# Cross attention of a two-layer perceiver: the first score pass on two 64-row halves of a 128-row stack, the stabilizer's split on GpSimd, quotients for two heads at a time

## The diff under test

The stack has 128 rows, in two halves of 64 rows. Each half holds rows for three products (first piece by first, second by first, first by second), six mask or position rows, and a few rows of further products, so that all 128 rows together give the second pass the six products as before. In the first pass a unit's two matmuls read different halves: the first 512 keys go by rows 0 to 63 of both stacks, the second 512 by rows 64 to 127 with queries from a new stack q1st, whose upper half holds a copy of the lower half's queries, brought by one DMA per head. The units come in pairs at four positions of TensorE's 16 steps. The greatest is negated and left in SBUF by VectorE, and its split into three pieces is done by four GpSimd operations. The turned rows are copied by ScalarE, and so are the turned output sums, which now lie in a slot of the second pass's PSUM; VectorE divides them for two heads and both batches at once, once in four. The key stack's load has nine DMAs in place of six. In layer 1 the first weight, the rough pieces and the first two query stacks are 128 rows too; rows with no query are filled with zeros.

```diff
-STK = 6 * DH
-CROW = STK
-XROWS = STK + 9
-SROWS = STK + 3
+CROW, Q1ROW, AUXROW, ZROW, HALF = 0, 10, 58, 66, 64
...
-K_PIECES = (0, 0, 0, 1, 1, 2)
-Q_PIECES = (0, 1, 2, 0, 1, 0)
+
+KEY_ROWS = ((3, 2, 0, 7), (10, 0, 0, DH), (26, 0, 0, DH), (42, 1, 0, DH),
+            (64, 2, 14, DH), (67, 2, 7, 14), (74, 0, 0, DH), (90, 0, 0, DH), (106, 1, 0, DH))
+Q_ROWS = ((3, 0, 0, 7), (10, 0, 0, DH), (26, 1, 0, DH), (42, 0, 0, DH),
+          (64, 0, 14, DH), (67, 0, 7, 14), (74, 2, 0, DH), (106, 1, 0, DH))
+ZERO_ROWS = ((CROW, NPIECE), (ZROW, 1), (90, DH), (AUXROW + HALF, 6))
...
     def load_k(self, eng, L, h, m, first=0, last=SK, signal=None):
-        for r, piece in enumerate(K_PIECES):
-            eng.dma_start(self.kst[r * DH:(r + 1) * DH, m, first:last],
-                          self.pr.kd[L][piece, ds(h * DH, DH), (m % B) * SK + first:(m % B) * SK + last]).then_inc(
+        for r, piece, d0, d1 in KEY_ROWS:
+            eng.dma_start(self.kst[r:r + d1 - d0, m, first:last],
+                          self.pr.kd[L][piece, ds(h * DH + d0, d1 - d0),
+                                        (m % B) * SK + first:(m % B) * SK + last]).then_inc(
                 self.k_in[L][m] if signal is None else signal, 16)
...
+    def second_q(self, eng, h, m, b):
+        eng.dma_start(self.q1st[HALF + Q1ROW:P, m, :], self.qall[Q1ROW:HALF, ds(h, 1), b, :].rearrange(
+            "r o q -> r (o q)")).then_inc(self.q1_in[m], 16)
...
-    def c_rows(self, dve, v, g, b):
-
-        link = Chain(dve, self.c_chain, CHAIN * g)
-        dve.wait_ge(self.mx, N1 * g + N1)
-        link(v.tensor_reduce(self.cwhole[:, :], self.top[:, b, :, :], AX, ALU.max))
-        split3_negated(v, link, [self.cp[:, :, k] for k in range(NPIECE)], self.cwhole[:, :], self.crest[:, :])
+    def clear_c(self, dve, v):
+        v.memset(self.cp[:, :, :], 0.0).then_inc(self.c_cleared, 1)
+        v.memset(self.nought[:, :], 0.0).then_inc(self.c_cleared, 1)
+        dve.wait_ge(self.c_cleared, 2)
+
+    def first_c_rows(self, dve, v):
+
+        link = Chain(dve, self.c_first)
+        dve.wait_ge(self.mx, N1)
+        link(v.tensor_reduce(self.cwhole[:, :], self.top[:, 0, :, :], AX, ALU.max, negate=True))
+        split3(v, link, [self.cp[:, :, k] for k in range(NPIECE)], self.cwhole[:, :], self.crest[:, :])
...
         o_sb = pr.sb(st, "o_sb", [P, B, S])
-        rcp = pr.sb(st, "rcp", [P, B, QT])
+        raw = pr.sb(st, "raw", [P, QT, B, H * (DH + 1)])
+        rcp = pr.sb(st, "rcp", [P, QT * B, NBUF // B])
         ps1 = pr.ps(st, "ps1", [P, 2, W1])
         ps2 = pr.ps(st, "ps2", [P, 3, 2, S])
         ps_o_whole = pr.ps(st, "ps_o", [P, 512])[:, :]
         ps_o = ps_o_whole[:, 0:S]
-        ps_c = ps2[0:NPIECE, C_SLOT, 0, 0:P].bitcast(BF16)
-        ps_f = [ps1[:, x, 0:QT * 64].rearrange("p (t d) -> p t d", t=QT) for x in range(2)]
+        ps_c = ps2[:, C_SLOT, 0, 0:P].bitcast(BF16)
+        ps_f = ps2[:, C_SLOT, 1, 0:QT * 64].rearrange("p (t d) -> p t d", t=QT)
...
-        def slot1(m, u):
-
-            return (m + u + 1 + (u >= 6)) % 2
...
                         wait_at(pr, sp, sc2, N2 * (g - NBUF + 1))
+                        buffers.second_q(sp, h, m, b)
                         buffers.keys.load_k(sp, buffers.L, h, m)
...
+                def c_rows(n):
+
+                    pool.wait_ge(c_max, n)
+                    link = Chain(pool, c_steps, C_STEPS * n - C_STEPS)
+                    g = nc.gpsimd
+                    whole, rest, nought = buffers.cwhole[:, :], buffers.crest[:, :], buffers.nought[:, :]
+                    link(g.tensor_tensor(cp[:, :, 0], whole, nought, ALU.add))
+                    link(g.tensor_tensor(rest, whole, cp[:, :, 0], ALU.subtract))
+                    link(g.tensor_tensor(cp[:, :, 1], rest, nought, ALU.add))
+                    link(g.tensor_tensor(cp[:, :, 2], rest, cp[:, :, 1], ALU.subtract))
...
+                        c_rows(g - 2)
                 for m in range(2, NBUF):
                     copy_v(*head_number(NG // NBUF - 1, m))
+                    c_rows(NG - NBUF + m)
...
-                def pass1(g, m, b, u, wait=True, finished=True):
+                def pass1(g, m, u, wait=True):
 
                     if u == 0:
 
                         pe.wait_ge(k_in[m], NK // NBUF * (g - m) + NK + buffers.n_aux)
                         if made_here and isinstance(g, int) and g < FIRST:
-                            pe.wait_ge(q_first[g], 1)
+                            pe.wait_ge(q_first[g], 2)
                             pe.wait_ge(aux_first, 16 * B)
                         else:
                             pe.wait_ge(q_ready, g + 1 - FIRST)
-                    if u == 6:
-                        pe.wait_ge(mx, N1 * g + u)
-                    elif u == 7 and finished:
-                        pe.wait_ge(o_done, 2 * (g - 1))
-                    elif wait:
+                            pe.wait_ge(buffers.q1_in[m], 4 * (g - m) + (16 if m >= (FIRST if made_here else 1) else 0))
+                    if wait:
                         pe.wait_ge(mx, N1 * g + u - 1)
                     qt, c = unit_of(u)
                     if not made_here and c == NC1 - 1 and isinstance(g, int) and g in (1, 3):
                         pe.wait_ge(buffers.keys.tail_in[m], NK)
+                    whole = made_here and isinstance(g, int) and g < FIRST
                     for x in range(W1 // 512):
-                        mm = pe.matmul(ps1[:, slot1(m, u), x * 512:(x + 1) * 512], qst[:, m, qt * P:(qt + 1) * P],
-                                       kst[:, m, c * W1 + x * 512:c * W1 + (x + 1) * 512], start=True, stop=True)
+                        rows = slice(0, P) if whole else slice(x * HALF, (x + 1) * HALF)
+                        queries = q1st if x and not whole else qst
+                        mm = pe.matmul(ps1[:, u % 2, x * 512:(x + 1) * 512], queries[rows, m, qt * P:(qt + 1) * P],
+                                       kst[rows, m, c * W1 + x * 512:c * W1 + (x + 1) * 512], start=True, stop=True)
                     mm.then_inc(sc1, 1)
 
                 def turn_c(g):
 
-                    pe.wait_ge(c_chain, CHAIN * g + CHAIN)
-                    if not (isinstance(g, int) and g == 0):
+                    if isinstance(g, int) and g == 0:
+                        pe.wait_ge(c_first, CHAIN)
+                    else:
+                        pe.wait_ge(c_steps, C_STEPS * g)
                         pe.wait_ge(probs_ready, N2 * (g - 1) + C_AFTER + 1)
                     for qt in range(QT):
                         mm = pe.transpose(ps_c[:, qt * P:(qt + 1) * P], cp[:, qt, :], pr.cb("identb"))
...
-                def finish(g, b, ahead=True):
+                def finish(g, b):
 
                     pe.wait_ge(o_copied, g + 1)
-                    if ahead:
-                        pe.wait_ge(mx, N1 * (g + 2) + 5)
-                    else:
-                        pe.wait_ge(mx, N1 * NG)
-                        pe.wait_ge(o_done, 2 * g)
+                    pe.wait_ge(probs_ready, N2 * g + N2 + (C_AFTER + 1 if not (isinstance(g, int) and g == NG - 1) else 0))
                     for qt in range(QT):
-                        mm = pe.matmul(ps_f[1 - b][:, qt, :], o_sb[:, b, qt * P:(qt + 1) * P], pr.cf("sel4"),
+                        mm = pe.matmul(ps_f[:, qt, :], o_sb[:, b, qt * P:(qt + 1) * P], pr.cf("sel4"),
                                        start=True, stop=True)
                     mm.then_inc(o_turned, 1)
...
-                        if u in SUMS_AT and SUMS_AT.index(u) < NPV - 1:
+                        if u == LAST_SUMS_AT and not first:
+                            pv_group(g - 1, 1 - b, NPV - 1)
+                        if u == LAST_SUMS_AT and first:
+                            for i in range(2, 4):
+                                pass1(g + 1, (m + 1) % NBUF, i)
+                        if u in SUMS_AT:
                             pv_group(g, b, SUMS_AT.index(u), first)
-                        if u == FINISH_AT and not first:
-                            finish(g - 1, 1 - b, ahead=not last)
-                        if u in PASS1_AT and not last:
-                            pass1(g + 1, (m + 1) % NBUF, 1 - b, 2 + PASS1_AT.index(u), finished=not first)
-                        if u in NEXT_AT and not last and place != "last but one":
-                            pass1(g + 2, (m + 2) % NBUF, b, NEXT_AT.index(u))
-                        if u == SUMS_AT[-1] and not first:
-                            pv_group(g - 1, 1 - b, NPV - 1)
+                        if u == TURN_AT and not first:
+                            finish(g - 1, 1 - b)
                         if u == TURN_AT and not last:
                             turn_c(g + 1)
-
-
-
-                SUMS_AT, FINISH_AT, TURN_AT = (6, 11, 13, 0), 7, 14
-                PASS1_AT, NEXT_AT = (0, 1, 2, 5, 9, 10), (11, 15)
+                        if u in PASS1_AT and not last:
+                            for i in range(2):
```

(183 more changed lines are left out.)

39 lines of the change are left out of this document (20 added, 19 removed).

## The computation

```python
q = split_heads(x @ qw + qb)         # B=2, 256 queries, H=16, DH=16
k = split_heads(ctx @ kw + kb)       # B=2, 4096 keys
v = split_heads(ctx @ vw + vb)
scores = einsum('bqhd,bkhd->bhqk', q, k) / sqrt(16)
scores = scores + mask               # layer 1: a relative-position term per head instead
probs = softmax(scores, axis=-1)
out = einsum('bhqk,bkhd->bqhd', probs, v)
```

## Baseline

| | us |
|---|---|
| median of 3 runs | 1697.72 (1696.73 to 1702.26) |
| span of the profiled execution | 1696.4 |
| TensorE matmul busy | 1610.3 (95%) |
| VectorE busy | 1139.9 (67%) |
| ScalarE busy | 861.8 (51%) |
| GpSimd busy | 287.9 (17%) |

### Its profile

How to read it: one execution, slowest core, us unless ns; L and a number is a source line. 1 busy time by engine, 2 the same in 40 slices (tenths; PEclk the granted TensorE clock), 3 DMA queues, 4 the chain that set the end, 5 groups by cost and what they waited for, 6 DMA issues and landing times. The chain is left out here.

```text
span 1696.4 us, 36130 instructions
## 1 busy us (share of the span) xinstructions
PE 1610.3 (95%) x12499; PEld 972.6 (57%) x12509; DVE 1139.9 (67%) x2013; ACT 861.8 (51%) x1784; POOL 287.9 (17%) x372
## 2 busy tenths in 40 slices
PE   9999999999999997998989999889999999989697
PEld 4444444544545444674868999644454454545496
DVE  6777788888888884738553111388888888845621
ACT  3222216777777775742531111257777777765332
POOL 1422220000000001020202444220000000000053
PEclk9999999999999999999989999989999999999898
DMA  6578756434334324300038999753443434204075
GB/s 204 179 204 219 207 164 135 67 56 71 59 62 68 56 38 135 60 1 1 1 132 267 335 309 311 231 94 58 70 61 59 71 56 66 46 1 102 13 219 143
DMA packets 150745, 196.29 MB, mean 116 GB/s; under 512 B 30426, under 2 KB 123964, under 8 KB 144624
## 3 DMA queue, kind: packets, MB, share of 16 engines
q1 hardware_dynamic: 141864, 188.83, 45.3%
q0 software_dynamic: 6720, 4.31, 1.5%
q10 hardware_dynamic: 2064, 1.87, 0.3%
HBM read 156.49 MB, written 41.39 MB: 117 GB/s over the span
## 5 line engine op out<-in xcount | busy, mean ns | idle before, releaser
L1225 ACT ACTIVATE probs<-ps 128x512 f32<-128x512 f32 x1024 | 558.4, 599 | 179.0 <-PE ps L1128 166.6
L1251 DVE TENSOR_REDUCE top<-ps 128x1 f32<-128x1024 f32 x504 | 594.1, 1220 | 61.4 <-PE ps L1107 47.6
L1128 PE MATMUL ps<-qst,kst 105*128 105x256 bf16 x2048 | 353.9, 276 | 7.6 <-DVE qst L1256 2.5
L1107 PE MATMUL ps<-kst,qst 105*128 105x512 bf16 x1008 | 305.0, 385 | 6.6 <-DVE top L1251 4.0
L1128 PEld LDWEIGHTS ps<-qst,kst 105*128 105x128 bf16 x2048 | 170.3, 100 | 228.0 <-ACT probs L1225 87.1
L1142 PE MATMUL ps_o<-probs,vst 128*32 128x256 f32 x4096 | 274.1, 385 | 2.3 <-ACT probs L1225 2.3
L1142 PEld LDWEIGHTS ps_o<-probs,vst 128*32 128x32 f32 x4096 | 106.8, 109 | 113.2 <-issue 50.9
L383 POOL COPY vst<-vall 128x512 f32 (+1 forms) x64 | 39.4, 615 | 697.5 <-PE ps_o L1142 694.4
L2350 PE MATMUL ps_h<-xe,vall 128*128 128x80 f32 x1024 | 149.6, 265 | 0.0
L2350 PEld LDWEIGHTS ps_h<-xe,vall 128*128 128x128 f32 x1024 | 136.4, 191 | 0.1
L1107 PEld LDWEIGHTS ps<-kst,qst 105*128 105x128 bf16 x1008 | 88.5, 98 | 63.5 <-issue 29.5
(11 more groups left out here) (444 smaller groups left out, 2011.4 us busy)
## 6 DMA issues: line engine op xcount, KB each, us to landing
kst<-kd SPq DMA_DIRECT2D x372, 128.0 KB
kd<-probs SPq DMA_DIRECT2D x64, 384.0 KB, 2.9
vall<-in_L_ffn_wg_dram SPq DMA_DIRECT2D x32, 512.0 KB, 6.0
vall<-in_L_ffn_wu_dram SPq DMA_DIRECT2D x32, 512.0 KB, 7.9
vall<-in_L_ffn_wd_dram SPq DMA_DIRECT2D x32, 512.0 KB, 6.1
w<-in_L_ffn_w_dram SPq DMA_DIRECT2D x16, 1024.0 KB, 7.6
vd<-square_weights SPq DMA_DIRECT2D x16, 512.0 KB, 4.1
vall<-vd SPq DMA_DIRECT2D x16, 512.0 KB, 6.2
```

Source lines behind the costliest of these rows:

```text
L1107: mm = pe.matmul(ps1[:, slot1(m, u), x * 512:(x + 1) * 512], qst[:, m, qt * P:(qt + 1) * P], kst[:, m, c * W1 + x * 512:c * W1 + (x + 1) * ...
L1128: mm = pe.matmul(ps2[:, SCORES2[u], x, :], kst[:, m, kt * P:(kt + 1) * P], qst[:, m, :], start=True, stop=True)
L1225: nc.scalar.activation(probs[:, u % SLOTS, :, :], ps2[:, SCORES2[u], :, :], ACT.Exp).then_inc(probs_ready, 1)
L1251: v.tensor_reduce(top[:, b, qt, c:c + 1], ps1[:, slot1(m, u), :], AX, ALU.max).then_inc(mx, 1)
```

## Measured

The edit saved 2.8% of the run time.

| | before | after |
|---|---|---|
| median, us | 1697.93 (1696.73 to 1702.26) | 1650.84 (1644.21 to 1652.9) |
| ratio | 1 | 0.9719 (0.9703 to 0.9735) |
| span of the profiled execution, us | 1696.4 | 1647.7 |

The change takes off about 47 us. The forecast was 90 us less, 1608 us, in a range of 1560 to 1655 us: the direction holds, and a little over half of the size.

A forecast was written before the change was run, and what follows sets the result against it. TensorE was taken to bound cross attention: 12.4 us a head less 1.7 for overlapping halves, 0.25 given back, makes 10.95. Saving 1.45 over 64 heads is 93 us, less some 3 for start loads: 1608 us, range 1560 to 1655.

The forecast's parts named there:

- TensorE sets the pace: In cross attention TensorE bounds the time: busy 59.5 of 60 us, VectorE 52.1, ScalarE 43.1, a head taking 12.4 us.
- The halves run side by side: In the first pass, a unit's two matmuls run at once on disjoint rows of the array, as sum groups share columns.
- They save 1.7 us a head: Overlapping first-pass halves take 1.7 us from TensorE's 12.4 us a head in cross attention, to 10.7 us.
- 4.1 us for four sum groups: TensorE's share of a cross-attention head for four sum groups at 1.07 us each, put at 4.1 us.
- the turning: TensorE's turns in a cross-attention head, taken as 0.9 us of the 1.5 us remaining for turns and waits.
- 0.25 us a head given back to waits: Three nearly level engines wait more for each other in cross attention: 0.25 us a head, giving 10.95 us, 1.45 saved.
- Late GpSimd steps: Risk in the stabilizer's split: halves overlap but GpSimd's four steps come a microsecond late, about 1670 us; no chance of its own.
- Some 3 us for larger start loads: Larger loads at the start cost some 3 us, taken off the 93 us saved over 64 heads.
- The rival: First-pass halves run one after the other, later stabilizer adds 0.4 us waiting a head: about 1722 us; chance of slower 0.08.

## Looking back

### Why the forecast had the direction right and the size too large

**The main cause.** The time fell by 47 us (ratio 0.9719, 0.9703 to 0.9735) mainly because TensorE, which sets the pace of the cross attention, streams the first pass on two half arrays at once. With the first pass put back on all 128 rows, one matmul after the other, the kernel took 1682.4 us: the halves are worth 34 us. The next gain comes from the stabilizer's split on GpSimd: with it put back on VectorE the kernel took 1666.8 us, 18 us more. Four pairs of first-pass units (a unit is 1,024 keys, two matmuls) in place of eight single ones are worth 11 us where all rows are used; the eight places tried are not those of the kernel before. Against this, the zero fills of the new stack by DMA cost 11 us: with a memset in their place the kernel took 1636.4 us. These add up to about 52 us, measured one at a time, each good to 4 or 5 us. The 5 us between that and 47 lie within this. Another run supports the sum: with the halves and the pairs both undone the kernel took 1693.3 us (ratio 0.9982), 3 us under the kernel before, where 18 less 11 would leave 7. The copies on ScalarE, the quotients for two heads and the nine loads of a key stack were not measured alone.

**TensorE sets the pace: right.** It was busy 59.5 of 60 us before, 59.9 after, and time added to its work came out in the kernel: with both matmuls of a unit on the lower 64 rows, which adds eight turns a head to the kernel on all rows, it took 55 us more.

**The halves run side by side: right.** In the trace the two 512-column matmuls of a unit start within 0.01 us of each other (421.94 and 421.94), and a pair follows the last after 0.23 us, where before every single matmul took 0.21.

**They save 1.7 us a head: wrong, and the step that failed.** The forecast took TensorE's work as 3.4 (second pass) + 1.7 (first pass) + 4.1 (sum groups) + 0.9 (turning the rows and the output) = 10.1 us, with nothing for going from the full array to half arrays. Each turn between a full-array and a half-array matmul costs 0.107 us: with both first-pass matmuls on the lower half, so that the array is turned but nothing overlaps, the kernel took 1736.0 us, 55 more than on all rows, over 64 heads and eight turns. That is 0.85 us a head, half of the 1.7. 10.1 and 0.85 are 10.95 us of work; added up from the starts in the timeline, a head of the changed kernel has 11.0 (an estimate from the head that starts at 419.44 us), and with the waits it takes 11.5. TensorEngine Tiling (Array Packing) of the Trainium skill states under Tiling Modes, Key Properties, that changing the tiling mode, and not just the tile, drains the TensorE; the gaps at the edges of the first pass agree, at about 0.1 us each in this kernel's trace (424.07 to 424.62 for four matmuls that take 0.45 where all rows are used).

A gap of this size could be read before the change, in front of the sum groups, which work on 32 columns of the array. Two second-pass matmuls take 0.22 us up to a first-pass one (422.01 to 422.23) and 0.31 up to a sum group (423.94 to 424.25), kernel before:

```profile
422.01 0.38 PE L1128 MATMUL ps<-qst,kst 105*128 105x256 bf16 x2
422.23 0.59 PE L1107 MATMUL ps<-kst,qst 105*128 105x512 bf16 x2
...
423.94 0.38 PE L1128 MATMUL ps<-qst,kst 105*128 105x256 bf16 x2
424.25 1.07 PE L1142 MATMUL ps_o<-probs,vst 128*32 128x256 f32 x16
```

The forecast's 4.1 us for four sum groups is also a slip, as four at 1.07 are 4.3. From start to start a group takes 1.00 and has about 0.1 us in front, 4.4 in all, and the turning is 0.6 rather than 0.9. The two terms together are right at 5.0.

**0.25 us a head given back to waits: a little small, and offset by a gain that was left out.** With the halves, TensorE's work falls by 0.85 us a head against the kernel on all rows, but the head only by 0.5 (34 us), so some 0.3 us goes to waits. Late GpSimd steps, one of the forecast's risks at about 1670 us, are not among them. The four steps are over at 428.88 us, and TensorE turns the rows at 429.98, behind a sum group and the output's turn; ScalarE waits 0.93 us for that:

```profile
428.68 0.20 POOL L1087 TENSOR_TENSOR cp<-crest,cp 128x2 bf16<-128x2 f32 x1
...
429.98 0.28 PE L1170 MATMUL ps<-constsb,cp 128*128 128x128 bf16 x2
430.39 0.19 ACT L1282 COPY raw<-ps 128x34 f32 x1 [0.93 <-PE ps L1170]
```

What the forecast did not see is that VectorE's small work mattered as well: it gave that relief no price, and the split alone is worth 18 us, 0.3 us a head. So the saving per head is not the 1.45 forecast, 1.7 less 0.25, but 0.95: 1.7, less 0.85 for the turns, and 0.1 gained by the rest. That 1651 us lies in the stated range is in part luck. With only the turns added, 54 us, the forecast would have been 1662 us, above its upper end of 1655; the relief that had no price made up for it.

**Some 3 us for larger start loads: wrong.** Layer 0's attention started 9.7 us later. The four fills write 26 rows of 32 pieces of 512 B, 832 packets. The queue moved 940 packets from 107 to 119 us, 78 a microsecond, so by estimate they held back the loads and stores behind them for about 11 us; with a memset in their place the kernel took 11 us less, and the next stores of key pieces went out 8.6 us earlier (116.08 in place of 124.70 us). VectorE waited 15.4 us for a buffer of key pieces, TensorE stood still, and its granted clock in the 7 us from 126 was 0.51 of full, near 1.2 of its 2.4 GHz.

**The rival** (halves one after the other, 1722 us) did not happen. With both matmuls on the lower half, so that they do follow each other, the kernel took 1736.0 us, and its cross attentions 12.8 us a head: the forecast's 12.4 and 0.4, but the added time is that of the turns, not a wait for the stabilizer.

The shortfall of 43 us is then 32 in the heads (0.5 us times 64: 54 for the turns, 22 gained back elsewhere), 7 in the lead-in, and about 4 that the two profiles do not assign.

### What to carry to other kernels

Before small matmuls are packed into parts of the array, count how often the stream goes between full and partial shapes: a visit must stream long enough to pay for two turns, so gather the packed matmuls in few visits (here half arrays won 34 us with two units a visit, and nothing with one). Sum an engine's path from distances between starts across the kinds of work, not from the streaming times of each kind. And price a new small fill by its packets in the queue that it shares, at the stage where it is issued, not by its bytes.

### What the runs showed of the hardware

- A turn of TensorE between 128-row and 64-row matmuls, either way, costs about 0.11 us (55 us over 512 turns), and shows as a start 0.08 to 0.12 us later than streaming would allow. Between first- and second-pass matmuls of equal row count there is none (0.45 us for four matmuls, 0.86 for the next four). Ahead of the sum groups, on 32 columns, a gap of 0.09 us stands in the kernel before too (0.31 us in place of 0.22).
- Two matmuls of 64 rows and 512 bf16 columns on the two halves of the rows, into different halves of a 1,024-column f32 PSUM tile, run fully side by side: starts at most 0.01 us apart, 0.23 us from pair to pair.
- In the stretch of the DMAs that fill 1 to 16 partitions from one 512 B row, the queue moved 41 GB/s at a DMA busy share of 0.22, and the key stores behind them went out 8.6 us later than without them.
- GpSimd did each of the four small steps of the split (128x2) in 0.20 us, 0.28 us from one to the next, against 0.17 and 0.20 us on VectorE.
